# Second attention of a six-stage decoder kernel: TensorE's steps without a loop, ACT's context copy ahead of its probability copy, value projections as 64-column pairs

### What does this kernel compute?

```python
b, s, _ = hidden_states.shape            # 2, 512, 128, normalised
def shape(x):
    return x.reshape(b, s, N_HEADS, D_KV).transpose(0, 2, 1, 3)   # 16 heads, 64
q = shape(hidden_states @ wq)
k = shape(hidden_states @ wk)
v = shape(hidden_states @ wv)
scores = jnp.einsum('bhqd,bhkd->bhqk', q, k)
position_bias = compute_bias(rel_bias, s, s)
scores = scores + position_bias
attn = jax.nn.softmax(scores.astype(jnp.float32), axis=-1).astype(scores.dtype)
out = jnp.einsum('bhqk,bhkd->bhqd', attn, v)
out = out.transpose(0, 2, 1, 3).reshape(b, s, INNER)
return out @ wo
```

### What does the change do?

Three edits. TensorE's steps are no longer in a `Fori` loop: the first six and four bodies of 16 steps are generated one after the other, with trip numbers known when the program is built; the other engines keep their loops. ACT copies the context (`RAW`) ahead of its copy of the transposed probabilities, in the same step, with the same waits. Each product of the value projections (128 columns of stationary matrix, 128 moving) is made as two products with 64 stationary columns, one for each half of the output's partitions. An increment of a semaphore on TensorE (`turn`), for which nothing waits, is left out as well.

```diff
                 if on(s, 2, last):
                     exponential(0)
                     exponential(1)
+                if on(s, 5, last) and act_takes_raw(s):
+                    r = s - 5
+                    act.wait_ge(sm["tpv_mm"], n - 4)
+                    act.wait_ge(sm["ctt_ready"], n - 4)
+                    sc.copy(RAW[:, r % RING, :], bank[6][:, 0:2 * P]).then_inc(sm["raw_ready"], 1)
                 if on(s, 3, last):
                     r = s - 3
                     act.wait_ge(sm["tt_mm"], (n - 3) * 2 + 1)
                     if s >= 5:
                         act.wait_ge(sm["tpv_mm"], n - 4)
                     sc.copy(probs_t(r)[:, 0, :], bank[4][:, :]).then_inc(sm["pta_ready"], 1)
-                if on(s, 5, last) and act_takes_raw(s):
-                    r = s - 5
-                    act.wait_ge(sm["tpv_mm"], n - 4)
-                    act.wait_ge(sm["ctt_ready"], n - 4)
-                    sc.copy(RAW[:, r % RING, :], bank[6][:, 0:2 * P]).then_inc(sm["raw_ready"], 1)
...
                         for k, (x_part, w_part) in enumerate(PRODUCTS):
-                            ins = mm(o[:, P * t:P * t + P], YP[:, x_part, tok:tok + P], WP[u][:, w_part, 2 * P:3 * P], start=(k == 0), stop=(k == 2))
+                            for half in range(2):
+                                d = TD * half
+                                ins = mm(o[d:d + TD, P * t:P * t + P], YP[:, x_part, tok + d:tok + d + TD], WP[u][:, w_part, 2 * P:3 * P],
+                                         start=(k == 0), stop=(k == 2))
...
                         pe.wait_ge(sm["ptb_ready"], n - 3)
-                    pe.sem_inc(sm["turn"], 1)
                     for kt in range(TG):
...
-            t5_steps(pe, t5_step)
+            for s in range(LAG):
+                t5_step(0, s, s, False)
+            for i in range(PAIRS // 2):
+                for s in range(LAG, LAG + BODY):
+                    t5_step(i, i * BODY + s, s, i == PAIRS // 2 - 1)
```

### Where does the old version spend its time?

How to read it: one execution, slowest core, us unless ns; L and a number is a source line. 1 busy time by engine, 2 the same in 40 slices (tenths; PEclk the granted TensorE clock), 3 DMA queues, 4 the chain that set the end, 5 groups by cost and what they waited for, 6 DMA issues and landing times.

```text
span 465.2 us, 14460 instructions
## 1 busy us (share of the span) xinstructions
PE 410.9 (88%) x5150; PEld 298.9 (64%) x5150; DVE 348.2 (75%) x944; ACT 293.5 (63%) x720; POOL 213.0 (46%) x552
## 2 busy tenths in 40 slices
PE   8999887996799998589999799969999997889877
PEld 6555555765667777257666467657676665777746
DVE  3797759785769989788778488866777886357786
ACT  3753535874378884398888588866888885322450
POOL 5160011560223558137776468665686786430200
PEclk9999899999999999999999899998999999998999
DMA  7399946500001131000000000000000000000001
GB/s 222 73 98 100 98 49 200 159 8 0 1 2 36 45 92 35 1 1 20 5 18 4 4 18 17 4 4 3 3 3 1 4 2 1 4 2 1 0 1 45
DMA packets 15641, 16.13 MB, mean 35 GB/s; under 512 B 1348, under 2 KB 12859, under 8 KB 15579
## 3 DMA queue, kind: packets, MB, share of 16 engines
q1 hardware_dynamic: 15579, 15.24, 16.1%
HBM read 10.52 MB, written 4.72 MB: 33 GB/s over the span
## 4 chain that ended last, share of the span: by engine, by line
PE 59%; DVE 17%; issue 8%; ACT 7%; POOL 6%; DMA 1%; POOLq 0%; ACTq 0%; DVEq 0%; SPq 0%
PE bank L1504 9%; PE bank L1455 8%; PE bank L1422 6%; PE bank L976 4%; PE bank L1290 4%; PE bank L1277 3%; PE bank L1371 3%; PE bank L1177 2%; PE bank L1496 2%; PE bank L1387 2%; ACT YT L901 2%; POOL CTW L553 1%; DVE Y L1668 1%; PE bank L1079 1%; PE bank L1093 1%
## 5 line engine op out<-in xcount | busy, mean ns | idle before, releaser
L882 ACT ACTIVATE SN<-SN,nmx 128x512 f32<-128x512 f32 x128 | 91.4, 718 | 0.0
L2036 DVE CUSTOM_DVE_ANT_0 SN<-bank,strip 128x512 f32<-128x512 f32 x128 | 82.7, 683 | 0.1
L1455 PE MATMUL bank<-TK,TQ 64*128 64x512 f16 x384 | 53.4, 384 | 9.3 <-issue 6.7
L1422 PEld LDWEIGHTS bank<-cs,SN 64*128 64x128 f32 x1024 | 42.6, 141 | 12.6 <-issue 0.9
L553 POOL TENSOR_TENSOR CTW<-YT 128x128 f32<-128x128 f32 x64 | 29.5, 461 | 42.8 <-ACT YT L901 40.3
L1422 PE MATMUL bank<-cs,SN 64*128 64x64 f32 x1024 | 43.0, 225 | 0.0
L896 ACT COPY PTO<-bank 128x512 f32<-128x512 f32 x32 | 18.7, 585 | 31.0 <-PE bank L1422 31.0
L1504 PE MATMUL bank<-Z,TV 128*64 128x128 f32 x512 | 34.3, 276 | 0.0
L981 PE MATMUL bank<-ones 128*128 128x128 f32 x228 | 33.3, 303 | 1.0 <-POOL konst L401 1.0
L1504 PE MATMUL bank<-PTO,TV 128*64 128x128 f32 x512 | 34.0, 275 | 0.0
L981 PEld LDWEIGHTS bank<-ones 128*128 128x128 f32 x228 | 31.2, 216 | 3.9 <-issue 2.5
(11 more groups left out here) (327 smaller groups left out, 970.9 us busy)
## 6 DMA issues: line engine op xcount, KB each, us to landing
bias_rows<-biasr SPq DMA_DIRECT2D x1, 4096.0 KB, 45.2
band<-bias_rows SPq DMA_DIRECT2D x1, 3072.0 KB, 11.4
wqkv<-in_twqkv SPq DMA_DIRECT2D x8, 192.0 KB, 2.7
w1s<-in_w SPq DMA_DIRECT2D x8, 128.0 KB, 2.1
w2s<-in_w SPq DMA_DIRECT2D x8, 128.0 KB, 2.3
wB<-in_wb SPq DMA_DIRECT2D x1, 753.0 KB, 6.2
wA<-in_wa SPq DMA_DIRECT2D x1, 520.0 KB, 5.0
X<-in_x SPq DMA_DIRECT2D x2, 256.0 KB, 3.3
```

The lines of the kernel that those rows point to most:

```text
L882: sc.activation(p, p, ACT.Exp, bias=nmx[:, r % RING, h:h + 1], scale=-1.0, accum_out=psm[:, r % RING, h:h + 1]).then_inc(sm["exp_ready"], 1)
L1422: ins = nc.tensor.transpose(bank[4 + half][:, c:c + TD], SN[q, r % RING, h, P * kt:P * kt + P], ident[q, q])
L1455: ins = mm(bank[2 * (s % 2) + h][:, :], TQ[u][r, q_part, S * b + P * qt:S * b + P * qt + P], TK[u][r, k_part, S * b:S * b + S], start=(k = ...
L2036: vv.tensor_tensor_reduce(out=SN[:, r1 % RING, h, :], in0=bank[2 * (r1 % 2) + h][:, :], in1=strip[u1][:, h, c1:c1 + S], scale=-1.0, scalar ...
```

### How fast was the old version?

| | |
|---|---|
| time, median of 3 runs | 467.98 us (467.89 to 471.2) |
| the profiled execution's own time | 467.08 us |
| its span | 465.2 us |
| TensorE matmul, busy | 410.9 us (88%), 5150 instructions |
| TensorE weight load, busy | 298.9 us (64%) |
| VectorE, busy | 348.2 us (75%) |
| ScalarE (ACT), busy | 293.5 us (63%) |
| GpSimd, busy | 213.0 us (46%) |
| share of the chain that ended last | TensorE 59%, VectorE 17%, issue 8%, ACT 7%, GpSimd 6% |

### What was expected?

TensorE was taken to bound the second attention. Gains of 9.5 + 7 + 0 + 1 = 17.5 us, less 1.5 us for ACT and VectorE, gave 452 us, with 447 to 460 us in 8 of 10 cases.

### What happened to the run time?

Change in run time: -5.8%.

The changed kernel takes 441.46 us (median of 4 runs, 441.07 to 445.0), the kernel before, run beside it, 469.27 us (467.89 to 471.2). The ratio is 0.9421, 95% interval 0.9357 to 0.9486. Executions over 1.5% above the fastest of their kernel count as slow and are left out of the ratios; only the run with one back edge left, further down, has any.

The account below looks back on a forecast made before the run.

Parts of the forecast that it names:

- The back edges: TensorE's waits at two loop back edges, 6.7 us, plus 2.8 us of low clock: both go when written out, 9.5 us.
- The context copy: TensorE's broadcast products wait 8.6 us for ACT's copy; moved into ACT's idle time, it saves 7 us of these.
- The value projections as pairs: 24 products of 64 columns would take 1.0 us where 12 take 0.84 us; pairs can overlap; counted as 0.
- Constant waits in place of register waits: Waits with constants instead of registers may give another 1 us.
- The 1.5 us taken off for ACT and VectorE as next limits: ACT and VectorE come close to setting the pace once TensorE waits less: 1.5 us off the gain.
- The strongest way to the other side: Code fetch stalls TensorE 3.2 us per body, value projections cost 2.6 us, ACT's copy brings nothing: about 477 us; slower 0.03.

### Why was the prediction right in direction and too small?

**The main cause of the 27.8 us is the place of the context copy, not the loop.** ACT made this copy, for which TensorE waits, behind a copy that needs this step's transposes, and so finished it too late. Moving it ahead, and nothing else, made the kernel 17.1 us faster (ratio 0.9633), writing out TensorE's steps alone 9.8 us (0.98), the pairs alone made it 5.1 us slower (1.0088). With the copy put back into the changed kernel it took 459.55 us in place of 441.46 us.

**The back edges: forecast 9.5 us (6.7 us of standing still, 2.8 us of low clock), right.** Two edges of TensorE's loop lengthened the steps around them by 9.0 us. They are 3.21 and 3.49 us of standing still and about 1.15 us each for one step at a lower clock, 2.3 us where 2.8 us were counted: behind the first the six score products took 1.47 us in place of 0.82 us, near the level of 1.2 GHz, and the granted clock of the 8 us around it was 0.82. That the other engines cross their own edges without loss was right too: with them written out as well the kernel took 440.53 us. What the forecast took for the price of an edge was the price in this place only. With the same loop shifted by 64, 128 and 192 instructions the two edges cost 15.2, 0.2 and 0.2 us. With the context copies made by VectorE, and TensorE's program unchanged, they cost 5.0 us. Where an edge was free, the profile has no transfer of code for TensorE in the trips behind it.

**The context copy: forecast 7 us, measured 17.1 us. This is the step that failed.** The forecast took the time that the profile books to the wait, 8.6 us, as the most that could be won, and took a part off. Two things were left out.

The first is what a wait undoes on either side of it. TensorE's rows around the broadcast products (the four that wait for the context copy) in a step with a key projection, with ACT's context copy and the weight load (PEld) of these products, before:

```profile
208.08 0.84 PE L1371 MATMUL bank<-YP,WP 128*64 128x512 f16 x6
208.73 0.38 ACT L901 COPY YT<-bank 128x256 f32<-128x256 f32 x1
209.25 0.14 PEld L1496 LDWEIGHTS bank<-identh,rpp 128*64 128x64 f16 x4 [0.81 <-issue]
209.25 0.30 PE L1496 MATMUL bank<-identh,rpp 128*64 128x128 f16 x4 [0.34 <-ACT YT L901]
209.38 1.09 PE L1504 MATMUL bank<-Z,TV 128*64 128x128 f32 x16
210.41 0.82 PE L1455 MATMUL bank<-TK,TQ 64*128 64x512 f16 x6
```

and in the changed kernel:

```profile
209.15 0.35 ACT L895 COPY YT<-bank 128x256 f32<-128x256 f32 x1
209.37 0.84 PE L1374 MATMUL bank<-YP,WP 128*64 128x512 f16 x6
209.83 0.33 PEld L1498 LDWEIGHTS bank<-identh,rpp 128*64 128x64 f16 x4
210.04 0.28 PE L1498 MATMUL bank<-identh,rpp 128*64 128x128 f16 x4
210.16 1.04 PE L1506 MATMUL bank<-Z,TV 128*64 128x128 f32 x16
211.13 0.82 PE L1457 MATMUL bank<-TK,TQ 64*128 64x512 f16 x6
```

From the start of the projection to the next scores it is 2.33 us before (210.41 - 208.08) and 1.76 us now (211.13 - 209.37): 0.57 us (0.50 us in the other steps of this kind), of which 0.34 us are booked as idle. The copy ended at 209.11 us before, behind the projection's end at 208.92 us; now it ends at 209.50 us, 0.7 us before the projection does. Now the broadcast products start 0.17 us ahead of the end of the projection (209.37 + 0.84 - 210.04), and their weights load under it, from 209.83 us; before, load and products started 0.33 us behind its end (209.25 - 208.92). The product with the values is 0.05 us shorter. In a step with a value projection 0.26 us are booked and 0.37 us lost (3.50 against 3.13 us, with the products of 128 columns). Over the 28 steps with a late copy and a projection, the shorter ones of the last body among them, this makes 11.8 us.

The second is the tail of the stage, of which the forecast did not speak. In its last eight steps TensorE makes an output tile as soon as GpSimd has the context, and GpSimd waits for the copy. There the late copy was in the chain twice in a step, before:

```profile
399.35 0.30 PE L1496 MATMUL bank<-identh,rpp 128*64 128x128 f16 x4 [0.95 <-ACT YT L901]
399.44 0.46 POOL L553 TENSOR_TENSOR CTW<-YT 128x128 f32<-128x128 f32 x1 [3.28 <-ACT YT L901]
...
400.94 1.51 PE L1387 MATMUL bank<-WOP,CTX 128*128 128x128 f16 x24 [0.39 <-POOL CTX L557]
```

TensorE waits 0.95 us for the copy, and the tile 0.39 us for GpSimd, which had started after the same copy. With the copy first, in the changed kernel:

```profile
372.73 1.50 PE L1390 MATMUL bank<-WOP,CTX 128*128 128x128 f16 x24
374.16 0.82 PE L1457 MATMUL bank<-TK,TQ 64*128 64x512 f16 x6
```

the tile starts without a wait. From the first to the last tile it is 28.08 us before and 24.22 us with the copy first alone: 3.9 us. The two things make 15.7 of the 17.1 us; the rest is within the scatter of the runs.

**The value projections as pairs: forecast 0, right for the kernel as changed, by luck.** With the pairs undone it took 441.73 us. A step with a value projection is 0.10 us shorter with them, 1.4 us in all, which the times do not resolve. 24 products take 0.86 us where 12 took 0.84 us, as they would if the two of a pair ran at once, for which the forecast had given no number. The Trainium skill, in "TensorE: Matmul & The Clock Gate", section "Part 3: Packing small matmuls — row/col tiling", says that small matmuls at different tile positions of the array run at the same time, and these numbers agree with it. In the kernel with the loop the pairs cost 5.1 us, of which 3.5 us are at the back edges (12.5 in place of 9.0 us); the rest is not placed. The length of the loop's body alone does not set this price: with the pairs and 128 increments ahead of the loop its edges cost 8.8 us, less than in the kernel without pairs.

**Constant waits in place of register waits: forecast 1 us.** Steps with a late copy and a projection are 3.40 us written out and 3.50 us in the loop, 2.4 us in 24 steps; with the copy first a step is the same in both, so in the changed kernel this term is no gain of its own.

**The 1.5 us taken off for ACT and VectorE as next limits: wrong.** With all context copies on VectorE, busy 92% of the stage, the changed kernel still took 441.26 us. In the middle of the stage TensorE sets the pace, busy 80 of 80 us.

**The strongest way to the other side, a stall for the fetch of the written-out code in each body, did not come.** The code is fetched, with 42 transfers on the queue put down to TensorE where the kernel before had 46, but without a stall: 80 us of the stage have no idle time on TensorE.

### What carries over to other kernels?

The idle time that a profile books to a wait can be well under what the wait costs on the engine that sets the pace: here the weight load and the start of the next products could not run under the work in front, and a second engine waited for the same event. Take the length of a whole step with and without the wait, from two steps of the same trace if there are such, and follow the event to everything that hangs on it, in the tail too. Put a copy whose input is long ready ahead of one that must wait for this step's work, even if both are on an engine with time to spare. And do not trust the price of a loop's back edge from one build: edits ahead of it, and one on another engine, made it dearer or free here. Written out, it was gone.

### What did the runs show of the hardware that was not expected?

- A back edge of TensorE's loop has no fixed price. The same body of 16 steps, shifted by 0, 64, 128 and 192 semaphore increments, lost 9.0, 15.2, 0.2 and 0.2 us at its two edges, and 5.0 us unshifted with the context copies on VectorE. Where it lost nothing, no code was fetched for TensorE in the trips behind the edge (none in 105 us with a shift of 128, 16 transfers in 100 us unshifted); where it stalls, it can stall a second time (1.9 us) in the middle of a group of transposes that waits for nothing.
- An increment of a semaphore on TensorE took 152 ns when 192 stood in a row with nothing to hide them (first matmul at 30.1 us in place of 1.0 us), while two in every step of 3 us cost nothing that shows: steps of 3.00 and 3.03 us with and without them.
- A wait with 0.34 us of booked idle time made its step 0.5 us longer, and with the late copy put back into the changed kernel 7.7 us of such waits went with 18 us of the kernel's time.
- After the same wait of 2.12 us TensorE ran twelve products of 512 columns in 1.49 us in one execution and in 2.77 us in another (granted clock 1.00 and 0.58), so 1.3 us between two profiles can be this alone.
